# Position tables of two heads as one block-diagonal product, and projections spread over all four units of a pair

### What does this kernel compute?

```python
def _cope(q, sim, pos_emb):
    G = jax.nn.sigmoid(sim)
    P = jnp.flip(jnp.cumsum(jnp.flip(G, axis=-1), axis=-1), axis=-1)
    P = jnp.minimum(P, T_MAX - 1)
    P_floor = jnp.floor(P)
    P_ceil_i = jnp.ceil(P).astype(jnp.int32)
    P_floor_i = P_floor.astype(jnp.int32)
    E = jnp.einsum('bnc,ct->bnt', q, pos_emb)      # the position table
    E_ceil = jnp.take_along_axis(E, P_ceil_i, axis=-1)
    E_floor = jnp.take_along_axis(E, P_floor_i, axis=-1)
    w = P - P_floor
    return w * E_ceil + (1.0 - w) * E_floor

q = x @ Wq
k, v = jnp.split(x @ Wkv, 2, axis=-1)
sim = jnp.einsum('bid,bjd->bij', q, k) * scale
sim = sim + _cope(q, sim, pos_emb)
attn = jax.nn.softmax(sim, axis=-1)
out = jnp.einsum('bij,bjd->bid', attn, v)
```

### What was edited?

Both heads' tables come from one product per 128 tokens: the float copy `raw` (both heads on 128 partitions) is the stationary operand, and `steps` becomes a block-diagonal 128 x 128 matrix with one head's 64 columns in each block. A use of E now covers 512 tokens of both heads with four matmuls; it covered 1024 tokens of one head with eight. The uses are put in another order and spread: one in unit 1, three in unit 2, two in units 3 and 0. `LOWS` numbers the uses that have a `lo` part.

```diff
-    USES = [("q", 0), ("q", 1), ("k", 0), ("k", 1), ("E", 0), ("v", 0), ("v", 1), ("E", 1)]
+    USES = [("q", 0), ("q", 1), ("E", 0), ("E", 1), ("k", 0), ("k", 1), ("v", 0), ("v", 1)]
-    SHARE = {2: range(0, 2), 3: range(2, 5), 0: range(5, 8)}
+    SHARE = {1: range(0, 1), 2: range(1, 4), 3: range(4, 6), 0: range(6, 8)}
+    LOWS = {0: 0, 1: 1, 4: 2, 5: 3}
...
-        sp.wait_ge(lo_set, 4 * n + i + 1)
+        sp.wait_ge(lo_set, 4 * n + LOWS[i] + 1)
...
-            h = half
-            for tokens in range(2):
-                pe.wait_ge(placed[tokens], PAIR_PLACED * n + Q_PLACED)
-            for t in range(8):
-                last = pe.matmul(m.pM[:, t * PTS:(t + 1) * PTS], m.qs[pp][h][:, t * 128:(t + 1) * 128].bitcast(FP32),
-                                 m.steps[:, :], start=True, stop=True)
+            for t in range(4):
+                last = pe.matmul(m.pM[:, t * 128:(t + 1) * 128], m.raw[half][:, t * 128:(t + 1) * 128], m.steps[:, :],
+                                 start=True, stop=True)
...
-                       m.tbl[pp][h][:, rows, :].unsqueeze(2).broadcast_to([128, NB, W // PTS, PTS]), ACT.Copy).then_inc(X_set, 1)
-        act.activation(vX[:, :, W - 1], m.tbl[pp][h][:, rows, 0], ACT.Copy).then_inc(E0_set, 1)
+                       m.tbl[pp][:, rows, h, :].unsqueeze(2).broadcast_to([128, NB, W // PTS, PTS]), ACT.Copy).then_inc(X_set, 1)
+        act.activation(vX[:, :, W - 1], m.tbl[pp][:, rows, h, 0], ACT.Copy).then_inc(E0_set, 1)
...
-            last = act.activation(m.tbl[pp][half][:, :, :], m.pM[:, :].rearrange("p (t d) -> p t d", t=8), ACT.Copy)
+            t = half * 4
+            last = act.activation(m.tbl[pp][:, t:t + 4, :, :], m.pM[:, :].rearrange("p (t h d) -> p t h d", t=4, h=2), ACT.Copy)
...
-        target = half + (1 if off in (2, 3) else 0)
+        target = half + (0 if off == 0 else 1)
...
-            link(dve.tensor_scalar(m.steps[:, :], diff, float(DH) ** 0.5, None, ALU.mult))
+            link(dve.memset(m.steps[:, :], 0.0))
+            for h in range(2):
+                rows, cols = slice(h * DH, (h + 1) * DH), slice(h * PTS, (h + 1) * PTS)
+                link(dve.tensor_scalar(m.steps[rows, cols], diff[rows, :], float(DH) ** 0.5, None, ALU.mult))
```

More of the change, by code:

```diff
@@ L593, in uses_before @@
         ahead = 0
-        for off in (0, 2, 3):
+        for off in range(4):
             if off <= s % UP:
@@ L597, in uses_before @@
                 ahead += len(uses) if off < s % UP else sum(1 for k in range(len(uses)) if PROJECT_AT[k] < c)
-        total = PJ * (2 * it + s // UP) + 5 + ahead
+        total = PJ * (2 * it + s // UP) + 6 + ahead
         if isinstance(it, int):
@@ L604, in _ @@
     def _(pe):
-        for i in range(5):
+        for i in range(6):
             pe_project(pe, 0, 0, i, 0, 1)
@@ L688, in _ @@
     def _(dve):
-        for i in range(4):
+        for i in LOWS:
             dve_low(dve, 0, i)
@@ L770, in __init__ @@
         self.va = two("va", [128, CHUNKS, 2, DH + 1])
-        self.tbl = [two(f"tbl{p}", [128, CHUNKS, PTS]) for p in range(2)]
-        self.steps = sb("steps", [128, PTS])
+        self.tbl = two("tbl", [128, CHUNKS, 2, PTS])
+        self.steps = sb("steps", [128, 2 * PTS])
         self.identR, self.onesR = sb("identR", [128, 128], F32R), sb("onesR", [128, 128], F32R)
```

### What does the profiler show before the change?

How to read it: one execution, slowest core, us unless ns; L and a number is a source line. 1 busy time by engine, 2 the same in 40 slices (tenths; PEclk the granted TensorE clock), 3 DMA queues, 4 the chain that set the end, 5 groups by cost and what they waited for, 6 DMA issues and landing times. The chain is left out here.

```text
span 3363.9 us, 49949 instructions
## 1 busy us (share of the span) xinstructions
PE 3076.8 (91%) x12210; PEld 1896.5 (56%) x12210; DVE 2881.5 (86%) x5509; ACT 1761.8 (52%) x3606; POOL 695.6 (21%) x1162
## 2 busy tenths in 40 slices
PE   4699999999999999999999999999999998388888
PEld 3465555556666555566666656556655664155554
DVE  5599999999999999999999999999999997267776
ACT  1355555555555555655555555555655655033332
POOL 0122222222112122211222222221221222033332
PEclk7799999999999999999999999999999999699999
DMA  3322222222222222222222222222222220434342
GB/s 134 100 62 62 62 61 62 59 58 60 61 60 57 61 61 62 61 62 61 62 61 62 61 62 61 62 60 62 61 62 61 44 45 9 117 94 96 101 95 57
DMA packets 186710, 223.74 MB, mean 67 GB/s; under 512 B 21240, under 2 KB 122752, under 8 KB 181632
## 3 DMA queue, kind: packets, MB, share of 16 engines
q1 hardware_dynamic: 184960, 217.61, 26.3%
q0 software_dynamic: 1536, 4.20, 0.4%
HBM read 94.33 MB, written 26.74 MB: 36 GB/s over the span
## 5 line engine op out<-in xcount | busy, mean ns | idle before, releaser
L371 PE MATMUL n_pO<-n_pr,n_va 128*65 128x512 f32 x2048 | 1070.4, 605 | 40.7 <-ACT n_oraw L445 24.5
L439 ACT ACTIVATE n_pr<-n_pT 128x512 f32<-128x512 f32 x1024 | 607.1, 594 | 556.8 <-PE n_pT L357 426.8
L353 PE MATMUL n_pT<-n_qs,n_ks 128*128 128x512 f32 x1536 | 780.5, 589 | 0.0
L454 POOL TENSOR_TENSOR n_wX<-n_T,n_C 128x192 f32<-128x192 f32 x512 | 289.4, 565 | 2212.1 <-DVE n_T L484 1502.0
L334 PE MATMUL n_pS<-n_ks,n_qs 128*128 128x512 f32 x2048 | 588.0, 410 | 76.7 <-DMA n_ks<-n_lo 57.4
L353 PEld LDWEIGHTS n_pT<-n_qs,n_ks 128*128 128x128 f32 x1536 | 292.0, 193 | 385.5 <-issue 361.1
L334 PEld LDWEIGHTS n_pS<-n_ks,n_qs 128*128 128x128 f32 x2048 | 371.7, 193 | 158.6 <-issue 91.6
L501 DVE COPY_PREDICATED n_X<-n_low_bits,n_X 128x752 f32<-128x752 uint8 (+2 forms) x384 | 412.3, 1074 | 37.0
L371 PEld LDWEIGHTS n_pO<-n_pr,n_va 128*65 128x65 f32 x2048 | 265.6, 137 | 270.6 <-issue 126.9
L501 DVE COPY_PREDICATED n_X<-n_high_bits,n_X 128x640 f32<-128x640 uint8 (+2 forms) x384 | 375.3, 977 | 22.5 <-DVE n_X L501 16.7
L475 DVE TENSOR_REDUCE n_fmax<-n_pS 128x1 f32<-128x512 f32 x512 | 348.4, 680 | 34.8 <-PE n_pS L334 34.7
(11 more groups left out here) (147 smaller groups left out, 4015.4 us busy)
## 6 DMA issues: line engine op xcount, KB each, us to landing
n_hTb<-hT_scratch SPq DMA_DIRECT2D x32, 1024.0 KB, 4.9
n_ks<-n_hi SPq DMA_DIRECT2D x256, 128.0 KB, 2.4
n_ks<-n_lo SPq DMA_DIRECT2D x256, 128.0 KB, 2.4
n_qs<-n_hi SPq DMA_DIRECT2D x128, 128.0 KB, 2.3
n_qs<-n_lo SPq DMA_DIRECT2D x128, 128.0 KB, 2.4
attnT_scratch<-n_oraw SPq DMA_DIRECT2D x128, 128.0 KB
aT<-attnT_scratch SPq DMA_DIRECT2D x32, 512.0 KB, 4.4
rc<-recip_scratch SPq DMA_DIRECT2D x64, 256.0 KB, 8.6
```

Of the source, the lines that this page charges most:

```text
L353: pe.matmul(bank[:, 0:IW], ks[:, c * 128:(c + 1) * 128], m.qs[pp][h][:, part * IW:(part + 1) * IW], start=(j == 0), stop=False)
L371: pe.matmul(m.pO[0:DH + 1, 0:IW], m.va[pp][:, c, h, :], m.pr[c % RING][:, 0:IW], start=(c == 0), stop=(c == CHUNKS - 1)).then_inc(pv_done, 1)
L439: act.activation(m.pr[c % RING][:, 0:IW], m.pT[c % 2][:, 0:IW], ACT.Exp).then_inc(exp_done, 1)
L454: gp.tensor_tensor(wX[:, t, 0:W], T[:, t, :], C[:, t, 0:W], ALU.subtract).then_inc(w_made, 1)
```

### How long did it take before?

| | |
|---|---|
| time, median of 3 | 3364.61 us (3363.66 to 3371.13) |
| profiled execution | 3365.57 us, span 3363.9 us |
| TensorE (PE) busy | 3076.8 us, 91%, 12210 instructions |
| VectorE (DVE) busy | 2881.5 us, 86% |
| ScalarE (ACT) busy | 1761.8 us, 52% |
| GpSimd (POOL) busy | 695.6 us, 21% |
| mean granted TensorE clock | 0.968 |

### What did the forecast say?

The prediction took the chain VectorE, eight DMAs, TensorE, VectorE's maxima to bound the pair's start, so the saved TensorE work gains about 0. Adding 10 us for the lowered clock to 3364.6 gave 3375 us, range 3322 to 3402.

### What happened to the run time?

Run time went up by 0.51%.

| | before | after |
|---|---|---|
| time, median | 3364.53 us (3362.01 to 3371.56) | 3382.18 us (3377.96 to 3386.86) |
| ratio, with its 95% interval | | 1.0051 (1.0041 to 1.0062) |
| profiled span | 3363.9 us | 3380.7 us |
| TensorE busy | 3076.8 us | 3045.2 us |
| mean granted TensorE clock | 0.968 | 0.962 |

What follows compares the result with a forecast made beforehand.

Steps and rivals of the forecast that it cites:

- The saved work: TensorE's table uses: 8 matmul records for 16, about 0.97 us for 1.89, saving 58 us over 64 uses.
- Where it goes: Start of each pair: chain through VectorE and DMAs keeps its order, key wait grows 1.89 to 3.7 us, gain about 0.
- The clock: TensorE behind the key wait: longer wait lowers the clock in one more pair in five, costing 10 us.
- The other side: TensorE paces the maxima's arrival, or even slots relieve VectorE's waits: most of 58 us returns, 3312 us; faster given 0.32.

### Why the change made the kernel slower, and where the prediction stood

The main cause: the saved TensorE work turned into a longer idle wait, and the lowered clock behind that wait delayed VectorE, which sets the pace. On average TensorE's wait for the keys of the next pair, which DMAs place, grew from 1.93 to 3.19 us, and the clock stayed full behind 10 of 28 waits before and behind none after. With twelve useless matmuls in that wait to keep TensorE busy the changed kernel took 3354.3 us instead of 3382.2, and with eight the kernel before took 3347.5 instead of 3364.5; without the lowered clock the two differ by 6.7 us instead of 17.6. So about 11 of the 17.6 us are the clock by these medians; by the length of the loop in the traces (below) it is at least 8 us. Most of the rest is a longer start ahead of the loop.

**The saved work.** It was predicted that a table use would fall from 1.89 to about 0.97 us, since matmul records here go by weight loads and not by moving columns. Right: it takes 1.05 us, the next group starts 0.92 us after its start, and with the block-diagonal product alone, in the old order, the wait grew by 0.94 us. The Trainium skill ("TensorE: Matmul & The Clock Gate", LDWEIGHTS) says that a weight load takes time by the columns of the stationary operand; 16 records with 64 moving columns took nearly as long here (1.89 us) as 16 with 128 (1.95 us), so the trace agrees that the moving columns do not set this time (the stationary operand has 128 columns in both).

**Where it goes.** It was predicted that one chain keeps its order and length: VectorE makes the second key half's `lo` part, eight DMA copies place the parts, TensorE makes the first score, VectorE takes its maxima; so the 58 us saved would bring nothing and only lengthen the key wait, to 3.7 us. The mechanism was right. From the end of that `lo` part to the first score it is 7.1 us before and after. Most of this is the issue of the copies: in the changed kernel SyncE issues the eight between 1553.97 and 1558.31 us, some 0.6 us apart, and the first score starts at 1561.04 us. The wait grew by 1.3 us and not by 1.8. The table use that left did take 1.85 us out of TensorE's work there (from the last scores of unit 3 to the value projection 7.87 us before, 6.02 after), but those scores now start 0.6 us later against the `lo` part (5.6 us ahead of its end, 6.2 before). The prediction had taken the other moves to cancel.

**The clock.** It was predicted that a longer wait lowers the clock in one more pair in five, at 1.5 us each, 10 us in all. The 1.5 us is nearly right: in the kernel before, unit 0 of an odd pair takes 20.9 us with the full clock and 22.5 with the lowered one. The share was too small, since 10 more waits in 28 lose the clock, more than one in three. And two things were not seen. In the loop only odd pairs pay, because VectorE stands still for about 2.5 us at the loop's turn before the even ones. And the lowered stretch can be longer: in the changed kernel the unit 0 of two of the 14 odd pairs takes 23.8 us, and over the 5 us behind their waits the granted clock is 0.50, where it is 0.66 to 0.72 behind the others. So it is luck that the forecast of 10 us for the clock is close to what the loop grew by: from first to last scan of VectorE the changed kernel takes 10.6 us more. In the two kernels with filler it takes 2.6 us more, so at least 8.0 us of the loop is the clock.

The traces show where these 2.6 us are as well: nearly all in the unit 0 of two odd pairs of the changed kernel with filler, 22.2 and 22.0 us for 20.9 and 20.8 in the other. There the stretch from the end of the `lo` part to the first score took 8.3 and 8.0 us, for about 6.9 in the other pairs. A pair of the kernel before has such late keys too (8.3 us), so nothing shows that the new order makes them.

The Trainium skill ("TensorE: Matmul & The Clock Gate", HAM oscillation) tells of a kernel whose every tile starts at the lowered clock because of the DMA wait ahead of it. The trace agrees in kind: 3.0 us of idle in a wait for copies, then a granted clock of 0.68 over 4.9 us.

**What was left out.** The prediction had no term for the fill, the start of the attention up to its first unit. There the key uses now stand behind both tables, and the first scan comes at 128.96 us instead of 123.82. The trace of the changed kernel shows the two tables and the first key use (TensorE, timeline):

```profile
100.60 1.16 PE L317 MATMUL n_pM<-n_steps,n_raw 128*128 128x128 f32 x8 [1.18 <-ACT n_hi L418]
102.44 1.16 PE L317 MATMUL n_pM<-n_steps,n_raw 128*128 128x128 f32 x8 [0.69 <-ACT n_tbl L425]
104.29 1.98 PE L307 MATMUL n_pM<-n_hTb,n_wd 128*128 128x512 f32 x4 [0.69 <-ACT n_tbl L425]
...
120.11 2.47 PE L332 MATMUL n_pS<-n_ks,n_qs 128*128 128x512 f32 x5 [7.45 <-DMA n_ks<-n_lo]
```

They put the keys back by 104.29 - 100.60 = 3.7 us. Another 1.3 us is a later first projection (90.68 us, before 89.42), which is not the change: in the seven kernels profiled it starts between 89.4 and 90.9 us, whatever the order. With the block-diagonal tables alone in the old order the first scan came at 123.79 us, so it is the order and not the product that costs the 3.7 us. The difference of the profiled spans is 5.1 (fill) + 10.6 (loop) + 1.1 (behind the loop) = 16.8 us; the part behind the loop varies by 7.5 us among the seven kernels, so the 1.1 us says nothing.

So the forecast of 3375 us came near 3382 with the right mechanism and a clock term right by luck; the 7 us that it lacks are for the most part the fill.

**The other side.** The strongest way to a faster kernel was that TensorE sets the pace and the 58 us come back. The runs exclude it: with every table matmul of the changed kernel done twice, which gives TensorE the saved work back, it took 3375.4 us, less than the 3382.2 without.

### What carries over to other kernels?

Before taking work off an engine, see which wait its idle time will join: where the wait is released by a chain that does not hold that engine, the saving is only idle time. On TensorE idle time is not free: here waits of about 2 us lowered the clock in most cases and waits of about 3 us in nearly all, and the next instructions are the ones that others wait for. When a reordering is judged, the fill before the first round is a term of its own.

### What did the runs show of the hardware?

Useless matmuls in a wait of 2 to 3 us make a kernel like this 0.5 to 0.9% faster (3364.5 to 3347.5 us, 3382.2 to 3354.3, 3383.5 to 3353.1), because the next 5 us run at the full clock. In the wait itself the granted clock was still 1.00 or 0.98; it was lowered behind it.

The length of the wait alone does not decide it. In one execution of the kernel before, of 26 waits of 1.8 to 2.0 us 9 left the clock full and 17 lowered it. All 28 of the changed kernel, 2.9 to 3.8 us, lowered it, but one of 3.16 us in the kernel before did not (TensorE's first score behind it, and its busy time, granted clock, DMA share and GB/s over the next 5 us):

```profile
359.30 1.17 PE L334 MATMUL n_pS<-n_ks,n_qs 128*128 128x512 f32 x4 [3.16 <-DMA n_ks<-n_lo]
```

```profile
359.40:364.40 5.00, 5.00 (x19) 1.00 0.02 5
```
